# New turn strings for two interleaved streams, with idle products spread through them

### What is the reference?

```python
x = x + L0_attn(ln(x))     # "delta": gated mix with a chunkwise delta rule
x = x + L0_xattn(ln(x), ctx)
x = x + L0_ffn(ln(x))
x = x + L1_attn(ln(x))     # causal attention, 16 heads of 8
x = x + L1_xattn(ln(x), ctx)
x = x + L1_ffn(ln(x))      # experts
x = x + L2_attn(ln(x))
x = x + L2_xattn(ln(x), ctx, mask)
x = x + L2_ffn(ln(x))      # 14 experts
x = x + L3_attn(ln(x))     # state-space scan ("mamba")
x = x + L3_xattn(ln(x), ctx, mask)
x = x + L3_ffn(ln(x))      # 8 experts with a capacity, rows scattered

# in the delta rule, for chunks of 32 tokens: a triangular matrix is inverted
for i in range(1, c):
    T = T.at[..., i, :i].add(einsum('bhnj,bhnji->bhni', T[..., i, :], T[..., :, :i]))
u = einsum('bhnij,bhnjd->bhnid', T + eye, vc)
```

### What was edited?

Nothing but the strings is changed. The order of "0" and "1" is another one in all ten strings, with the same number of each, so every piece of work is still there. TensorE's string for the loop has 1683 "w" where it had 1193, and the one for the end 1848 where it had 1308. The loop's strings are run three times, so the kernel issues 3 x 1683 + 1848 = 6897 idle products where it issued 4887, which is 2010 more. Long unbroken runs of "w" are broken up by single pieces of work, and "w" also stands between pieces of the delta section, where few stood before. The diff, cut to a few lines of the strings of TensorE and VectorE for the loop:

```diff
@@ -63,106 +63,116 @@
 TURNS = [
-    ("1100wwwwwwwwwwwwwwww1ww0101000wwwwwwwwwwwww1wwww111101wwwwwwwwwwwwwwwwwwwwwwwwwwwwwwwwwwww011wwwwwwwwwwwwww"
-     "wwww101110111101wwww1110111111011111110wwww1wwwwwwwww1111www0111111110011000101011011010101001011wwwww1wwww"
-     "wwwwwwwwwwwwww0w01010www1000w010www10011011110011111111110101111001www011001wwwwwwwwwwww1wwww10www010001001"
...
+    ("www1www0wwwwwww1wwwwwwww0ww1wwwww010000wwwwww1wwwwwwwwwwwwww1wwwww11w1w1wwwwwwwwwww1www0wwwwwwwwwwwww1w1ww0"
+     "wwww1w11www1wwww1ww0www1ww1ww0ww11011www1011111101111011w1w1w1w1w1111011ww1w1w11w0000011100111011010101101w"
+     "1ww1w0wwwwww0www1wwwwwwwwww0ww0w0w1wwww0w01w0w0ww001100101wwwww111100111111111101011111000110ww1wwwwwwwwwww"
...
-     "0000000101011110011000011100000011000000101001101110011001010000100000011w010111w11www010000010wwwwwwwwwwww"
-     "wwwwww000000110w11010wwwwwwwwwwww00010100000wwwwwwwwwwwwwwwwwwwwwwwwwwwwwww10001000010wwwwwwwwwwwwwwwwww011"
...
+     "1111w10110www0100ww0ww0ww1001000w010000www0000wwww0w0wwwwwwwww0wwwwwwwwwwww1wwwwww0wwwwww0wwww01w0110100w10"
+     "000w0ww0w0w0w1w0w0wwwww0w00ww1w00ww001w00w01ww1wwww0wwww0wwwwwww0wwww1wwwwwwwwwwwww0w1ww00w0www0ww0w01wwwww"
+     "www0w10w000000000w00111011100000001100000111001100010110010101000001100110000100100001w1w011wwwwww1w0ww11ww"
+     "w10ww1000wwww001wwwwwwwwwwwwwwwww00000010w1ww0wwwwww1wwwwww11wwww0wwwww0www0ww1wwwwwww01wwwwwwww0www0wwwwww"
+     "wwwwwwwwwwwwwwwwwwwww0wwwwwwwwwwwwwwwww0wwwwww0www0wwwwwwwwwww0wwwwwwwwwwwwwwwwwww0w1w0wwwwww0ww01w000www1w"
...
-    ("10101101100100100011100010101001011010000101101001010010110101001010101101100110001111011001111111101111110"
...
+    ("10101011100100101110000011010001010101100100101001010001010101011001011101100100011011111001111111111011110"
...
```

More of the change, by code:

```diff
@@ L113 @@
-    ("01101010010000001111000100010011000000110110110110111101011100111111010001111000001011010000001111000010100"
-     "1010000001101101101101111010111001111111010001100"),
-    ("110100111000"),
+    ("www1www0wwwwwww1wwwwwwww0ww1wwwww010000wwwwww1wwwwwwwwwwwwww1wwwww11w1w1wwwwwwwwwww1www0wwwwwwwwwwwww1w1ww0"
+     "wwww1w11www1wwww1ww0www1ww1ww0ww11011www1011111101111011w1w1w1w1w1111011ww1w1w11w0000011100111011010101101w"
+     "1ww1w0wwwwww0www1wwwwwwwwww0ww0w0w1wwww0w01w0w0ww001100101wwwww111100111111111101011111000110ww1wwwwwwwwwww"
+     "0wwwww1wwww1w0www0w1www0001001www111w1w11w1w11w11ww11111ww11110ww01ww1ww1wwww0w1www0wwwww0wwww0w0www1wwww1w"
+     "110w11ww0www0w1w1ww11111110111111111011111110111100011001110000011111000010100111110111111110010010011w11w1"
+     "w0ww1ww1ww0wwwwww1w111w1w1w0w1w00w1w0w01w00ww1w1w0010w100w10w100w1w11w1w100100011101010111001ww001wwwwww1w0"
+     "wwwww11wwwww10w1101wwwww0wwwwwwww1wwww1wwwww0www1www0ww0011w0ww0w101www0www101wwww0w01w0w10wwwww11w01010w1w"
+     "www1w010www10000011001100100010101w0w011010w100w10w00100100001000000000000110www001www1w0w0w11www1011101101"
+     "1111w10110www0100ww0ww0ww1001000w010000www0000wwww0w0wwwwwwwww0wwwwwwwwwwww1wwwwww0wwwwww0wwww01w0110100w10"
[3 more added lines that the diff above has]
+     "wwwwwwwwwwwwwwwwwwwww0wwwwwwwwwwwwwwwww0wwwwww0www0wwwwwwwwwww0wwwwwwwwwwwwwwwwwww0w1w0wwwwww0ww01w000www1w"
+     "ww0w0www110w0wwww0wwwwwwwwwwwwwwwww0w0w0010wwwwwww0w0www1wwwwwwwww0wwww1ww0w1w000www0001w00wwwww0wwwwww00ww"
+     "www0wwww0www0ww1ww0wwww1ww0w011010100110100010010111w0w00w0111ww0ww1w1www0w1ww1www0ww1wwwwwwwwwwwwwwwww0w10"
+     "11010000100100000110001w001w1wwww011wwww00w11110111111111111ww011w10101w00100w1wwww1wwwwww1wwwwwww1www0wwww"
+     "wwwww1wwwwwwww1wwwww1wwwwww0wwwwww1ww01wwwwwww1ww1w1ww1wwwwwwwwwwww01wwwww1wwww110111ww101w10w1w111w111ww10"
+     "1w11111w11wwww101w11w11w11w0000111001101011111111010101w1w01wwwwww1wwww0ww0wwwww0ww00ww1000w1000w1ww0wwwww1"
+     "0011111101011111111110011110110w01ww1w0wwwwwwwww0wwwwwwwww1wwwww1ww0ww0100ww0w100w1111111111w11111111w11101"
+     "w10ww0wwww1www0w1wwwwwwwwwwwww0ww0wwww1wwwww0ww1wwwwwwww1www01w1w11www010w111111101111111110011111111100111"
+     "01000010111111101011010000101101011110111010010011w1111wwwww1w0www0wwwwww111w11ww1w010ww0www1w0w1w0w01001ww"
+     "www01www1ww00ww10w01010ww0w1010111www00110101010001011ww1011w1w1wwww0wwwwww10w1ww11w01ww1w1wwwwww010wwwwwww"
+     "0www0wwwwww0www10www1ww00w01ww1w11www001ww010w0101w0001ww001011101011000w10100001001100101010110ww01w000100"
+     "001000000000010010w0www0wwww0101wwwww0111101111011111101w1wwwww0w1w000001001000w010010w00000www0wwwwww0www0"
+     "w0wwwwwwwwwwwwwwwwwwww0wwww1w0110wwww011w0000010000w0ww0w00www010wwwwww0www0ww00010101w00wwwwwwwwww0wwww1ww"
+     "w0wwwwwww0ww0ww10www0w0www01w0w10w0w00w0w0w000w10w11000110100011000011010001010001110w000110000100001001100"
+     "01100000011wwww01w1www0w11www11www1010001wwww0www0ww100ww000w0wwwww0www1w00www1ww1wwww1wwwwwww0wwwwwwwwwww0"
+     "wwwwwwwwwww01wwwwww01wwwwwwwwwwwwwwwww0wwwwwwwwwwwwwww0wwwwwwwwwwwwwwww0wwwwwwwwww0w0www0wwwwwwwww0www0wwww"
+     "www0ww0wwwwwwwwwwwwwwwww0ww0ww10w0w0wwwwww1ww10w00wwwwwwwwwww0ww0wwwww0wwwww110w00ww0ww1wwww0wwwww0wwwwww0w"
+     "w1wwww01w0w0w01w0w0www0wwwwww0wwwww0wwwww1www1www0wwwwwwwwwwwww1www0w0wwww1w000110w10ww1101001w00w1w0w10www"
+     "w1w0w100w0w10ww10011w1wwww011www1w0wwwwwwwwwwwww1wwww00wwwww1ww001100001001000001w010www1w10ww0ww0ww10www01"
+     "1011111011111w111111111111"),
@@ new lines @@
+    ("10011000010101010100101101111011010000100100100100110010100010111100101111001000110000110111110011111000001"
+     "00101111110100111111111111111011111000011011000101111101111111010011001111011111111101010010011001100110000"
+     "10110110010001001010001100100000100110101101001001001000010010010110100001011110000100000100100000010010011"
+     "01010001001100010001100100001010001001001010111101110100000100000000010110100101100101010100111100101001111"
+     "10011011101101110101010000111101010111111011000001110010010110111011101110100100011010001001001011000001111"
+     "10010111100010011100010011111001111100001001001111101101011111111111111011100100111111011001001111011111001"
+     "00110111110111111110101001011001010100100101010011000011000110001010100000100110011011000101010010000010010"
+     "11100000111011000010000100000100000011010010101000010010010100011010000100100001001101101111110010000100000"
+     "000010111001000110010101001110110110011011110101011011110101010001011011011111011111"),
@@ new lines @@
+    ("10101011100100101110000011010001010101100100101001010001010101011001011101100100011011111001111111111011110"
+     "01010101111111011110110001001101000110010001100010100010100010011010100110010110110100111001011110010000000"
+     "00001111110101111110111011001100111001011101001111011011101010010101011010101110001000110010010000111101011"
+     "00010001000001110101100100101000010100000000000010101110110110111001101110111111110110110100101110110111011"
+     "01010100000101101100010000010010011101100010000010110010000111010000100010000001010111011111100000101000010"
+     "00100110010001001010100011100011001111110111101100011011110011001101010111000001100100010011010010110100001"
+     "10011101000110111101100100010111101110111111110111110011001011111110111011100001010110001100100011001100000"
+     "01010010011001011010010111010110011001011110001000000000011111101011111111010110011001110010111010100111110"
+     "10110110100101010110101110001000110001001000110011100010100011000011101011001010010010001000000001000101011"
+     "11010100110011011101111111111110010101011011011100101101010100000111011001000000101000101010011001000000111"
+     "0001010010101000010100001111110111110000100100000001001011001000001000110010101100011100111011111011101111"),
@@ L116 @@
+    ("10101010010000001111000100001101000000110110110101111101101100111111010010110000011011001000001111000010001"
+     "1100000001101101110101111011011001111111001001100"),
+    ("110110011000"),
 ]
 END_TURNS = [
[L118 to L127, removed]
-     "0w11w11w10100000101wwwwwwww000000wwwwww10110110wwwwwwwwwwwwww0000010000wwwwwwwwwwwwwwwwww0000wwwwwwwwwwwwww"
-     "wwwwww01000w1www00100wwwwwwwwwwwwwwwww100001wwwwwww00010wwwwwwwwww0100wwwwwwwwwwwwwwwww10w0100001000wwwwwww"
-     "wwwwww1000110000ww11001101010001100wwww011001w1www011010001111wwwwwwwwwwwwwwwwwww0www1010110000100100000011"
-     "0010100wwww1wwwwwwwwwww0110111ww011111011101111w1111w01100100011wwwwwwwwwwwwwwwwwwww1wwww11wwwwwwwwww0wwwww"
-     "wwwwwwwwwwwwwwww10wwww111wwwwwwwwwwwwww010111wwwwwwwww0wwwwwwwwwwww1111111011wwww110111wwwww1111www01111111"
-     "1000110100101101111101011101www111001ww10111010101wwww0010wwww00www100www100wwww010010011101011001111111111"
-     "011111w011www0100010w1wwwwww11wwwww11wwwwwwwwwwwwww1110111011011111101100111w1101wwwwww101wwww0wwwww1wwww11"
-     "11110wwwww011111111111111111110011111110011101100101001111001101101001011001101111110wwww1wwwwwwwwwwwwww01w"
-     "ww11110110010www111111001wwwwwwwwwwwwwwwww01w01wwwwwwwwwwwww110www01www10101111wwwww10101001ww1011100001010"
```

(80 more changed lines are left out.)

### Where does the old version spend its time?

The page is one execution under the profiler, slowest core; times in us unless marked ns, Lnnn a source line. Parts: engine busy times, 40 slices in busy tenths (PEclk is TensorE's granted clock), DMA queues, the critical chain, the costliest instruction groups (busy, mean ns, idle before and its releaser), DMA issues. The chain is left out here.

```text
span 4099.9 us, 100990 instructions
## 1 busy us (share of the span) xinstructions
PE 3809.7 (93%) x41447; PEld 2740.3 (67%) x41447; DVE 3002.7 (73%) x7740; ACT 1911.3 (47%) x4424; POOL 640.6 (16%) x924
## 2 busy tenths in 40 slices
PE   4899989999999989999989998999999999999987
PEld 3576666676666676676767666676766667666765
DVE  5668777686877868778776877868787687876762
ACT  2355444545336453464435644355543645335441
POOL 2110212111120121202111020210212012120003
PEclk6899989999999989999899998999999999999998
DMA  3300000000000000000000000000000000000012
GB/s 96 80 2 1 10 1 10 1 5 6 5 7 1 9 2 9 2 2 9 2 10 2 1 10 1 10 2 1 10 1 10 1 9 2 7 2 1 4 37 69
DMA packets 52824, 46.00 MB, mean 11 GB/s; under 512 B 8354, under 2 KB 48914, under 8 KB 52126
## 3 DMA queue, kind: packets, MB, share of 16 engines
q1 hardware_dynamic: 48076, 32.94, 3.0%
q0 software_dynamic: 2560, 5.79, 0.4%
q10 hardware_dynamic: 1714, 0.63, 0.1%
HBM read 27.25 MB, written 12.62 MB: 10 GB/s over the span
## 5 line engine op out<-in xcount | busy, mean ns | idle before, releaser
L2560 PE MATMUL banks<-ident_bf 128*128 128x256 bf16 x4887 | 699.3, 284 | 56.0 <-issue 21.7
L2560 PEld LDWEIGHTS banks<-ident_bf 128*128 128x128 bf16 x4887 | 486.5, 103 | 196.1 <-issue 58.4
L1014 DVE TENSOR_REDUCE scratch<-banks 128x4 f32<-128x512 f32 x512 | 324.0, 684 | 91.0 <-PE banks L838 37.8
L865 PE MATMUL banks<-scratch 32*128 32x512 f32 x2048 | 346.2, 655 | 8.5 <-DVE scratch L1849 5.1
L980 ACT ACTIVATE scratch<-banks 128x512 f32<-128x512 f32 x512 | 269.0, 601 | 154.6 <-PE banks L835 73.3
L1698 PE MATMUL banks<-scratch,w_ident 128*128 128x256 f32 x1024 | 283.4, 401 | 56.2 <-DVE scratch L1849 55.3
L423 ACT ACT_TABLE_LOAD x254 | 325.9, 1283 | 12.0 <-PE banks L1190 7.4
L1843 DVE TENSOR_TENSOR_SCAN scratch<-scratch 128x512 f32<-128x512 f32 x256 | 314.3, 1228 | 10.8 <-ACT scratch L1786 5.9
L1786 ACT ACTIVATE scratch<-scratch,ssm_A 128x256 f32<-128x256 f32 x512 | 229.2, 501 | 183.6 <-DVE scratch L1843 171.8
L686 POOL TENSOR_TENSOR 0_rstd<-0_var,minus_half 128x2 f32<-128x2 f32 x96 | 77.8, 810 | 1177.3 <-DVE 0_var L704 954.9
L1363 ACT ACTIVATE scratch<-banks,w_e_b 128x256 f32<-128x256 f32 x448 | 193.6, 475 | 143.6 <-PE banks L1319 142.5
(11 more groups left out here) (513 smaller groups left out, 7708.7 us busy)
## 6 DMA issues: line engine op xcount, KB each, us to landing
expert_in<-scratch SPq DMA_DIRECT2D x1, 4112.0 KB, 27.1
experts<-in_e_W SPq DMA_DIRECT2D x14, 256.0 KB, 5.6
scratch<-expert_in SPq DMA_DIRECT2D x2, 1542.0 KB, 12.2
w_e_W<-in_e_W SPq DMA_DIRECT2D x3, 704.0 KB
experts<-in_e_w SPq DMA_DIRECT2D x1, 1792.0 KB, 7.9
experts<-in_e_w SPq DMA_DIRECT2D x2, 896.0 KB, 11.9
scratch<-expert_in SPq DMA_DIRECT2D x2, 514.0 KB, 4.2
1_xres<-in_x SPq DMA_DIRECT2D x8, 128.0 KB, 2.5
```

Source lines behind the costliest of these rows:

```text
L865: last = pe.matmul(row_tiles(t), lhs[r, col(s)], rhs[r, s], start=True, stop=letter == "S" and mask is None, skip_group_check=True)
L1014: P.give(dve.tensor_reduce(negm[:, s, NI * j:NI * j + NI], row_tiles(t), X, ALU.max, negate=True), f"{nm}.S{s}{j}")
L2560: pe.matmul(banks[:, bank, 0:N].rearrange("p (s f) -> p s f", s=G), ident_bf[:], spread(ident_bf[:], G), start=True, stop=True, skip_group ...
```

### What were the times without the change?

| what | value |
| --- | --- |
| median of 3 runs | 4094.82 us (4090.7 to 4095.64) |
| the profiled execution's own time | 4101.76 us |
| its span | 4099.9 us |
| mean granted TensorE clock | 0.951 |
| TensorE products busy | 3809.7 us (93%), 41447 instructions |
| VectorE busy | 3002.7 us (73%) |
| ScalarE busy | 1911.3 us (47%) |
| GpSimd busy | 640.6 us (16%) |
| idle products (line 2560) | 4887, of 41447 on TensorE |

### Faster or slower?

Change in run time: +0.63%.

The kernel with the new strings took 4119.67 us (median; 4118.45 to 4129.15) beside 4093.99 us for the one before in the same comparison. The ratio is 1.0063, with a 95% interval of 1.0042 to 1.0084: slower by some 26 us. The mean granted clock rose from 0.951 to 0.981, and the profiled span from 4099.9 us to 4117.9 us.

A forecast was written before the change was run, and what follows sets the result against it. The prediction took TensorE to be nearly always occupied and to bound the kernel. From 4095 us it added 70 for delayed work and took off 100 for the clock and 10 for fewer waits: 4055 us, range 3965 to 4130 us.

The forecast's parts named there:

- TensorE sets the pace, and its idle products fill waits: Where the strings act, TensorE is occupied 472.84 of 500 us; idle products fill places where it would wait.
- At 143 ns they would take 288 us, a quarter of them a loss, about 70 us: On TensorE, 2010 added idle products take 288 us, a quarter standing where real work could run: about 70 us lost.
- A clock gain of about 100 us: On TensorE, a clock of 1.00 instead of 0.96 is worth 164 us, of which about 100 us come back.
- the 60%: Share taken of the 164 us for TensorE's full clock, as VectorE hides some slow time and some falls remain.
- Another 10 us from fewer long waits: On TensorE, fewer long waits in the new order may add some 10 us of gain.
- The way to the other side: On TensorE, clock stays 0.96, half the added products delay real work: near 4150 us; slower by over 0.2%: chance 0.29.

The follow-up runs named there:

- the run with a clock of 0.964: The new kernel, its order kept, without 2010 idle products ahead of ready work outside stretches where the earlier clock fell: 4073.65 us, ratio 0.9955.

### Why was the prediction wrong?

The main cause: the kernel has 2010 more idle products, and most of the time that they took up wasn't idle before. TensorE spent 197.3 us more on idle products (839.0 us after 641.7), while its idle time fell by 68.3 us and the rest of its work, mostly by the higher clock, got 111.0 us shorter, so the profiled span grew by 18.0 us. What tipped it is the idle products that stood ahead of ready work where the clock was full. With 2010 of them taken out there, and the new order kept, the kernel took 4073.65 us (ratio to before 0.9955), and the new kernel 4119.67 us (1.0063).

- **TensorE sets the pace, and its idle products fill waits: right, but only as long as they stand in a wait.** The kernel without 2010 products that stood ahead of ready work took 4073.65 us; without the 2010 that held up ready work least it took 4183.15 us. Counted over the traces, idle products stood ahead of ready work for 234.5 us before and for 636.9 us after.
- **"At 143 ns they would take 288 us, a quarter of them a loss, about 70 us": this step failed.** The loss was 129 us: of the 197.3 us that were added, only 68.3 us, a third, are matched by less idle time, and two thirds are not. The quarter had no row behind it. I had taken the busy count to hide waits that the products could fall into; they were mostly put in between pieces that were ready, as six products of the delta section show, which took 1.56 us before and 2.79 us after, with six idle products among them. The price was too high, which was in the change's favour: 98 ns for each added product and not 143 ns, since the busy time of a group counts the last product of each run until its result has landed, some 270 ns, where the next product can start 109 ns behind it. The Trainium skill, "TensorE: Matmul & The Clock Gate", section "Back-to-back issue gap", gives the isolated spacing at full clock as the columns over 2.4 plus 2.5 ns, which makes an estimate of 109 ns for 256 columns; the trace agrees, with 109 ns between most idle products in a row.
- **A clock gain of about 100 us: right in mechanism and size.** The clock rose from 0.951 to 0.981 and the time at 1.2 GHz fell from 403.5 to 161.7 us. That is 60% of it, as assumed; but the 60% was a guess, so that it hit is luck. The rest of TensorE's work became 111.0 us shorter, near half of the 241.8 us. The Trainium skill says in "TensorE: Matmul & The Clock Gate", under "Terms", that the penalty is about the throttled time times the missing share of the clock; from the 241.8 us this makes an estimate of 121 us, and the trace agrees to within 10 us.
- **Another 10 us from fewer long waits: not shown.** TensorE's wait for the scan products fell from 55.3 to 16.3 us and its whole idle time by 68.3 us, but how much of that is the new order and how much the idle products that now stand there wasn't separated.
- **The sum.** The forecast had 4095 + 70 - 100 - 10 = 4055 us. With 129 us in the place of 70 it would have been 4114 us, on the other side; this one term moves it there. The profiled execution's terms are 4099.9 + 197.3 - 111.0 - 68.3 = 4117.9 us.
- **The way to the other side** that was named had the clock staying at 0.96 and half of the added products delaying real work, with a time near 4150 us. That added products delay real work came in (129 of 197.3 us), the clock's part didn't: it was 0.981. Its time didn't follow from its terms either, as half of 288 us on top of 4095 us is some 4240 us.
- **Where it was lost.** In one turn of the loop, the two stretches behind the delta section's small products, which ran at 1.2 GHz for 27.3 us each before, got 247 idle products more and became 7.4 us shorter. The rest of the turn got 243 more and became 10.4 us longer.
- **The new order of the pieces isn't the cause as such.** With 4887 idle products, as many as before, it ran in 4073.65 us, faster than before. How much of that gain is the order's, and how much the better places of the idle products, wasn't separated: carrying before's products into the new order gave 4134.16 us, and after's into the old order 4255.01 us, and in both more idle products stand ahead of ready work than in the kernel that they were taken from (315.4 us after 234.5, and 694.8 us after 636.9).

### What carries over to other kernels?

Price every idle product at the distance to the next product's start, here mostly 109 ns, and count as free only those that start before the next piece's last semaphore is set. Ahead of ready work they paid here only where the clock would otherwise fall, and then hardly more than they cost: taking 1875 of them out of those stretches left the time alike (4123.04 us against 4119.67 us in another comparison, ratios to before 1.0069 and 1.0063). A higher granted clock or a busier TensorE is no gain by itself; the run with a clock of 0.964 was the fastest, and that with 0.981 was slower than before.

### What was not expected of the hardware?

The clock fell after TensorE had been busy without a gap. In 1470 to 1490 us of before, its products were busy for 20.00 of 20 us by the records, 382 of the 466 being products of 32x32 blocks and their like, and from 1490 us on the granted clock was 0.76 and 0.64 over 20 us each. In the new kernel, with idle products among and behind the small ones, it was 1.00 there; with 1875 idle products taken out of just such stretches, the time at 1.2 GHz in the whole kernel went from 161.7 back to 385.7 us. Their length mattered too: with 6897 idle products in the same places but of 128 columns and not 256, the time at 1.2 GHz was 465.0 us, more even than the 403.5 us of before.
